# The second layer of a graph network moved into the program of the heads

**Profile.** How to read it: one execution, slowest core, us unless ns; L and a number is a source line. 1 busy time by engine, 2 the same in 40 slices (tenths; PEclk the granted TensorE clock), 3 DMA queues, 4 the chain that set the end, 5 groups by cost and what they waited for, 6 DMA issues and landing times. The chain is left out here.

```text
span 1883.6 us, 25278 instructions
## 1 busy us (share of the span) xinstructions
PE 1763.3 (94%) x8704; PEld 1187.6 (63%) x8704; DVE 1471.8 (78%) x2532; ACT 768.8 (41%) x1176; POOL 74.2 (4%) x59
## 2 busy tenths in 40 slices
PE   7999978899999999999999999999999999187889
PEld 3444435657668586675857667585766758177449
DVE  8989677878878778778788877877787887879741
ACT  4677044534444353444435434353443434135120
POOL 0000000000000000000000000000000000622300
PEclk9999989899999999999999999999999999598899
DMA  7452121222342231412234142222414222310001
GB/s 261 136 150 69 38 68 65 76 87 61 93 122 71 76 107 55 129 53 92 78 101 121 43 129 54 93 79 76 137 18 127 70 76 87 131 34 1 31 28 68
DMA packets 131330, 159.52 MB, mean 85 GB/s; under 512 B 23144, under 2 KB 98712, under 8 KB 128416
## 3 DMA queue, kind: packets, MB, share of 16 engines
q1 hardware_dynamic: 130192, 155.21, 27.2%
q10 hardware_dynamic: 1040, 3.15, 0.4%
HBM read 151.41 MB, written 6.92 MB: 84 GB/s over the span
## 5 line engine op out<-in xcount | busy, mean ns | idle before, releaser
L1188 PE MATMUL ps<-p_high,xh 128*128 128x512 f16 x720 | 273.6, 380 | 2.2 <-DVE work L666 2.0
L1188 PE MATMUL ps<-p_low,xh 128*128 128x512 f16 x720 | 273.4, 380 | 0.0
L1188 PE MATMUL ps<-p_high,xl 128*128 128x512 f16 x720 | 273.2, 379 | 0.0
L1091 PE MATMUL ps<-dst_hot,src_hot 128*128 128x512 f16 x1024 | 223.7, 381 | 11.8 <-ACT ones L864 6.2
L1208 PE MATMUL ps<-z_high,w_high 128*128 128x512 f32 x576 | 225.7, 392 | 4.7 <-DVE w_low L674 3.1
L1208 PE MATMUL ps<-z_low,w_high 128*128 128x512 f32 x576 | 224.2, 389 | 0.0
L1208 PE MATMUL ps<-z_high,w_low 128*128 128x512 f32 x576 | 224.2, 389 | 0.0
L1091 PEld LDWEIGHTS ps<-dst_hot,src_hot 128*128 128x128 f16 x1024 | 100.3, 98 | 134.6 <-DVE src_hot L504 6.5
L1221 PE MATMUL ps<-w_high,h_high 128*128 128x512 f32 (+1 forms) x768 | 153.3, 342 | 3.6 <-DVE w_low L679 3.6
L1221 PE MATMUL ps<-w_low,h_high 128*128 128x512 f32 (+1 forms) x768 | 149.6, 337 | 0.0
L1221 PE MATMUL ps<-w_high,h_low 128*128 128x512 f32 (+1 forms) x768 | 149.3, 337 | 0.0
(11 more groups left out here) (235 smaller groups left out, 2971.9 us busy)
## 6 DMA issues: line engine op xcount, KB each, us to landing
w_raw<-in_L_gnn_W_dram SPq DMA_DIRECT2D x196, 384.0 KB, 3.7
wv<-in_L_gnn_W_dram SPq DMA_DIRECT2D x48, 384.0 KB, 3.6
mask_half<-mask_dram SPq DMA_DIRECT2D x16, 1024.0 KB, 7.9
as_row<-logit_rows SPq DMA_DIRECT2D x18, 512.0 KB, 5.1
ab_rows<-ab_dram SPq DMA_DIRECT2D x17, 512.0 KB, 5.2
arow<-in_L_gnn_a_src_dram SPq DMA_DIRECT2D x8, 384.0 KB, 4.5
arow<-in_L_gnn_a_dst_dram SPq DMA_DIRECT2D x8, 384.0 KB, 5.7
xt<-in_x_dram ACTq DMA_DIRECT2D x1, 3072.0 KB, 21.9
```

Source lines behind the costliest of these rows:

```text
L1091: mm = pe.matmul(ps[:, b, :], src_hot[:, c % RING, b * P:(b + 1) * P], dst_hot[:, c % RING, :], start=(j == 0), stop=(j == CG - 1))
L1188: mm = pe.matmul(bank[(k + 1) % 2], a[:, s, kk], b[j][:, s, :], start=(s == 0 and n == 0), stop=(s == NT - 1 and n == 2))
```

**Old kernel.**

- time, median of 3: 1886.32 us (1885.65 to 1887.08)
- profiled execution, its own time: 1885.52 us
- its span: 1883.6 us
- PE busy: 1763.3 us (94%)
- DVE busy: 1471.8 us (78%)
- ACT busy: 768.8 us (41%)
- POOL busy: 74.2 us (4%)

**Computes.**

```python
def gat_layer(x, W, a_s, a_d, b, edge_index, concat):   # layer 1: 8 heads of 768, layer 2: 1 head of 768
    h = (x @ W).reshape(n, H, C)
    alpha_s, alpha_d = einsum('nhc,hc->nh', h, a_s), einsum('nhc,hc->nh', h, a_d)
    e = leaky_relu(alpha_s[src] + alpha_d[dst], 0.2)
    e = exp(e - segment_max(e, dst)[dst])
    msg = h[src] * (e / segment_sum(e, dst)[dst])[:, :, None]
    return segment_sum(msg, dst) + b

h = maximum(layernorm(x), 0)
h2 = gat_layer(elu(gat_layer(h, W1, ...)), W2, ...)
x = x + h2                                   # x1
h = maximum(layernorm(x), 0)                 # x2
dinv = rsqrt(degree(dst) + 1)                # each node also has a loop to itself
out = x + segment_sum((h @ Wg)[row] * dinv[row] * dinv[col], col) + bg
```

**Modification.** The three programs of the second layer become tails of the programs of the heads, on the same engines. The last half-head no longer makes the weights of a next half-head; it loads h2's first half, the masks and x, takes the first half's row sums, splits its h2, takes maxima over the first 512 sources and adds b2 to x. The last h2 product goes bank by bank, with a copy after each. Attention runs by source tile, four target tiles at a time, then two, then one and one. GpSimd does nothing in the tail; its low parts and biases go to DVE. Some terms of the exponents go from DVE to ACT (`negated_terms`, two ACT passes per step beside the exponential and the high part). The layernorm roots are taken in batches of 4, 2 and 2 tiles. The convolution's PSUM results are read by ACT and DVE without a copy between. The diff, cut:

```diff
+        LAST_BUT_ONE = (W1_AT, W2_AT, P_AT, 12, 13, None, None)
+        LAST = (W1_AT, W2_AT, {}, NT * KT, 12, None, None)
+        END = 2 * H - 2
...
+        REDUCTIONS = [(kind, t) for t in range(DT) for kind in ("as", "ad")]
+        REDUCTIONS += [("first", t) for t in range(NT)]
+        REDUCTIONS += [("as", t) for t in range(DT, NT)]
+        REDUCTIONS += [("second", t) for t in range(DT)]
+        REDUCTIONS += [("ad", t) for t in range(DT, NT)]
+        REDUCTIONS += [("second", t) for t in range(DT, NT)]
...
+        def load_first_half(sp):
+            sp.wait_ge(m_z, (END + 1) * KT + S)
+            sp.wait_ge(m_store, 16 + S)
+            sp.dma_start(hraw[:].rearrange("p t d -> p (t d)"), h2_dram.rearrange("p b c -> p (b c)")).then_inc(t_h, 16)
+            sp.wait_ge(m_terms, (END + 2) * NT + S)
+            sp.dma_start(b2row[:], b2.partition_broadcast(P)).then_inc(t_b2, 16)
...
+        def load_masks(sp):
+            sp.wait_ge(m_z, (END + 2) * KT + S)
+            sp.wait_ge(m_top, (END + 2) * DT + S)
+            for f in range(2):
+                sp.dma_start(mask2[:, f * DT:(f + 1) * DT, :], mask_dram[f]).then_inc(t_mask, 16)
...
+        def early_tail_step(dve, t):
+            if 1 <= t <= DT:
+                if t == 1:
+                    dve.wait_ge(t_h, 16)
+                    dve.wait_ge(m_a2, 32)
+                for kind in ("as", "ad"):
+                    reduction(dve, kind, t - 1)
+            if t == DT + 1:
+                source_columns(dve, 0)
+            if 8 <= t < 8 + DT:
+                h2_low(dve, t - 8)
+                if t == 8:
+                    dve.wait_ge(t_asr, 16)
+                    dve.wait_ge(t_mask, 32)
+                for n in range(2):
+                    reduction(dve, "first", 2 * (t - 8) + n)
+            if 10 <= t <= 12:
+                if t == 10:
+                    dve.wait_ge(t_b2, 16)
+                    dve.wait_ge(t_x, 16)
+                for n in range(2 * (t - 10), 2 * (t - 10) + (2 if t < 12 else 4)):
+                    dve.tensor_tensor(xt2[:, n, :], xt2[:, n, :], b2row[:], ALU.add).then_inc(t_xb, 1)
...
+        def exponent2(dve, n):
+            if n == 0:
+                dve.wait_ge(t_abp, 2)
+                dve.tensor_scalar(ta2[:, 0, :], ps[:, 7, :], lc2[:, 0, 0:1], 0.0, ALU.add, ALU.min).then_inc(t_steep, 1)
+                dve.wait_ge(t_steep, 1)
+                dve.wait_ge(t_tb, 1)
+                dve.scalar_tensor_tensor(out=ta2[:, 0, :], in0=tb2[:, 0, :], scalar=-1.0, in1=ta2[:, 0, :],
+                                         op0=ALU.mult, op1=ALU.max).then_inc(t_expo, 1)
+                return
+            dve.wait_ge(t_tb, 2 * n + 1)
+            dve.tensor_tensor(ta2[:, n % 2, :], ta2[:, n % 2, :], tb2[:, n % 2, :], ALU.min).then_inc(t_expo, 1)
...
+        def vector_tail(dve):
+            for t in range(DT, NT):
+                dve.wait_ge(t_raw, (2, 3, 5, 6)[t - DT])
+                reduction(dve, "as", t)
+            source_columns(dve, 1)
+            dve.wait_ge(t_row, 1)
+            for t in range(DT):
+                reduction(dve, "second", t)
+            score_maxima(dve, 0)
+            reduction(dve, "ad", DT)
+            for n in range(2 * NT):
+                exponent2(dve, n)
+                if n == 0:
+                    reduction(dve, "ad", DT + 1)
+                elif n <= DT:
+                    h2_low(dve, DT + n - 1)
+                    if n <= 2:
+                        reduction(dve, "ad", DT + 1 + n)
+                    else:
+                        if n == 3:
+                            dve.wait_ge(t_rowk, 1)
+                        for t in range(2 * n - 2, 2 * n):
+                            reduction(dve, "second", t)
+                        if n == 4:
+                            score_maxima(dve, 1)
+                if n >= 1:
+                    weights2_low(dve, n - 1)
+                weights2(dve, n)
+                if n >= NT:
+                    add_loops(dve, n - NT)
+                if n in (NT + 1, NT + 2):
+                    x1_made(dve, n - NT - 1)
+            weights2_low(dve, 2 * NT - 1)
+            for t in (2, 3):
+                x1_made(dve, t)
+            for t in range(4):
+                x1_stats(dve, t)
+                counts_low(dve, 2 * t)
+                counts_low(dve, 2 * t + 1)
+            variance(dve, 0, 4)
+            for t in (4, 5):
+                x1_made(dve, t)
+            inverse_root(dve, 0, 4, 1, 1)
+            dve.wait_ge(t_deg, 1)
+            dve.tensor_copy(root[:, 0, NT:2 * NT], ps[:, 0, 0:2 * NT].rearrange("p (t o) -> p t o", o=2)
+                            [:, :, 0:1].rearrange("p t o -> p (t o)")).then_inc(t_dk, 1)
+            x1_made(dve, 6)
+            inverse_root(dve, NT, 2 * NT, 2, 6)
+            dve.wait_ge(t_rs, 11)
+            dve.tensor_scalar(dinv[:, 0, :], root[:, 5, NT:2 * NT], XS, None, ALU.mult).then_inc(t_rs, 1)
+            dve.tensor_scalar(dinv[:, 1, :], root[:, 5, NT:2 * NT], 1.0 / XS, None, ALU.mult).then_inc(t_rs, 1)
+            x2_scales(dve, 0, 4, 13)
+            for s in range(4):
+                x2_normed(dve, s, 14)
+                if s >= 1:
+                    x2_low(dve, s - 1)
+            x1_stats(dve, 4)
+            x1_stats(dve, 5)
+            variance(dve, 4, 6)
+            x2_low(dve, 3)
+            inverse_root(dve, 4, 6, 3, 15)
+            x2_scales(dve, 4, 6, 20)
+            x2_normed(dve, 4, 21)
+            x2_normed(dve, 5, 21)
+            x2_low(dve, 4)
...
+            for n in range(2 * KT):
+                hf, k = divmod(n, KT)
+                dve.wait_ge(g_zh, n + 1)
+                dve.tensor_tensor(z3l[:, k, hf * HALF:(hf + 1) * HALF], ps[:, k if hf == 0 else 6 + k % 2, :],
+                                  f32(z3h[:, k, hf * HALF:(hf + 1) * HALF]), ALU.subtract).then_inc(g_zl, 1)
...
+        def early_scalar_step(act, t):
+            if t == 7:
+                act.wait_ge(m_zt, (END + 2) * KT + S)
+                act.wait_ge(m_den, END + 2 + S)
+                act.dma_start(xt2[:], x.rearrange("(t p) d -> p t d", p=P)).then_inc(t_x, 16)
+                act.wait_ge(m_z, (END + 2) * KT + S)
+                act.wait_ge(m_terms, (END + 2) * NT + S)
+                act.wait_ge(t_h, 16)
+            if 7 <= t < 7 + DT:
+                h2_high(act, t - 7)
+            if t == 7 + DT:
+                h2_extra(act, 0)
...
+        def scalar_tail(act):
+            for b in range(6):
+                act.wait_ge(t_bank, b + 1)
+                if b == 0:
+                    act.wait_ge(m_zl, (END + 2) * KT + S)
+                    act.wait_ge(m_hl, (END + 2) * KT + S)
+                act.activation(work[:, b, :], h2ps[:, b, :], ACT.Copy).then_inc(t_raw, 1)
+            act.wait_ge(t_raw, 6)
+            for t in range(DT, NT):
+                h2_high(act, t)
+            h2_extra(act, 1)
+            act.wait_ge(t_row, 1)
+            act.wait_ge(t_red, reduced("second", DT - 1))
+            act.activation(asx[:], ps[:, 5, :], ACT.Copy).then_inc(t_rowk, 1)
+            negated_terms(act, 0)
+            act.activation(abr[0][:, 1, :], ps[:, 6, :], ACT.Copy).then_inc(t_abk, 1)
+            for n in range(2 * NT):
+                hf, s = divmod(n, NT)
+                act.wait_ge(t_expo, n + 1)
+                act.activation(ta2[:, n % 2, :], ta2[:, n % 2, :], ACT.Exp, scale=1.0 if n == 0 else -1.0).then_inc(t_exp, 1)
+                if n == 0:
+                    act.activation(abr[0][:, 0, :], ps[:, 7, :], ACT.Copy).then_inc(t_abk, 1)
+                if n + 1 < 2 * NT:
+                    negated_terms(act, n + 1)
+                act.wait_ge(t_p, n + 1)
+                act.activation(p2h[hf][:, s, :], tb2[:, n % 2, :], ACT.Copy).then_inc(t_ph, 1)
+            for s in range(NT):
+                counts_high(act, s)
+            act.wait_ge(t_rs, 1)
+            square_roots(act, 0, 4)
+            act.wait_ge(t_dk, 1)
+            square_roots(act, NT, 2 * NT)
...
+        def last_h2_tile(pe):
+            i = KT - 1
+            pe.wait_ge(m_hl, 2 * H * KT + S)
+            pe.wait_ge(m_w2l, 2 * H * KT + S)
+            for b in range(6):
+                for t in range(DT):
+                    lo, hi = max(t * D, b * 512), min((t + 1) * D, (b + 1) * 512)
+                    if lo < hi:
+                        for a, w in ((hh, w2h), (hh, w2l), (hl, w2h)):
+                            mm = pe.matmul(h2ps[:, b, lo - b * 512:hi - b * 512], a[:, i % 3, t * P:(t + 1) * P],
+                                           w[:, i % 2, lo - t * D:hi - t * D], start=False, stop=True,
+                                           skip_group_check=True)
...
+        def second_rows(pe):
+            def row(out, columns):
+                for t in range(DT):
+                    mm = pe.matmul(out[:, t * P:(t + 1) * P], columns[:, t:t + 1].to_broadcast([P, P]), ident[:],
```

(239 more changed lines are left out.)

793 lines of the change are left out of this document (274 added, 519 removed).

**Outcome.** The edit saved 3.2% of the run time.

| | before | after |
|---|---|---|
| time, median | 1886.42 us | 1824.69 us |
| profiled execution, its own time | 1885.52 us | 1827.1 us |
| its span | 1883.6 us | 1825.3 us |
| PE busy | 1763.3 us | 1761.5 us (97%) |
| DVE busy | 1471.8 us | 1390.8 us (76%) |

The ratio is 0.9677, 95% interval 0.9665 to 0.9689: 61.7 us faster. The forecast was 1828 us. TensorE is busy for 1.8 us less only; the rest of the 58.3 us by which the span shrank is idle time of TensorE that is gone. (The profiled execution of the kernel after was 2.4 us slower than the median, so its trace shows 58.3 us of the 61.7.)

A forecast was written before the change was run, and what follows sets the result against it. TensorE's long waits were taken to set the end, 63.9 us in four. 40 us from these, 8 from shorter waits and 10 from the clock sum to 58 us, so 1828 us, range 1812 to 1846.

The forecast's parts named there:

- The chain after the last h2 bank: Between the last h2 product and attention: copy, row sum, maxima, score steps, rows and first weight take 11 us instead of 40.9.
- The 15.3 us wait for x1: Before attention's second half: shrinks to about 13 us, as DVE has about 17 us of work against TensorE's 8 us tile.
- The 7.7 us for the normalized rows: TensorE's wait for the normalized rows: all 7.7 us should vanish behind attention's last tile.
- 8 us more from shorter waits: The shorter waits between the four long ones: 8 us more gained, beside 40 us from the long ones.
- DVE runs at its own pace without GpSimd: A 512-wide DVE operation, 1216 ns beside GpSimd, took 688 in the heads; pays for inherited low parts, not counted again.
- The clock gives back 10 us: Whole tail: TensorE's low clock comes back in part, 10 us taken from 4.9 and 5.0 us in two stretches.
- The way to end slower: Last half-head: 5 MB of loads stall TensorE 25 us, inherited DVE work costs 40 us; near 1892 us; slower 0.04.

**Why the prediction was right, and where its steps were not.**

The main cause: the kernel is 61.7 us faster because TensorE's idle time in the second layer is gone, 76.2 us of waits before against 15.0 us after, and not because it computes faster (busy 1763.3 and 1761.5 us). Two things did most of it. Taking GpSimd out of the second layer of the kernel before, and nothing else, gave 24.7 us: the wait for the row sums fell from 34.8 to 16.7 us, since one of DVE's 16 row sums took 2062 to 2112 ns beside GpSimd and 947 to 960 ns with GpSimd out. Doing the tail's early work in the last half-head is worth 26.8 us in the kernel after: with it moved behind, the wait for the row sums was 31.0 us, 12.7 of them a row's trip through DRAM that the kernel before did not make, so of the 61.7 us the early work holds less than 26.8. Two orders on DVE carry further waits: with x1 of the first tiles made behind all weights the kernel lost 12.5 us, with the layernorm roots in one batch 10.0 us. These prices, each uncertain by some 3 to 4 us, were taken from different kernels and overlap; that they can be added was not tried. What the copy of h2 bank by bank, the ACT terms and the direct reads of PSUM are worth alone was not tried either.

- *The chain after the last h2 bank costs 11 us where 40.9 were.* The mechanism was right, the size not: the waits for the row sums and the maxima went from 34.8 and 6.1 us to 1.3 and 3.5, 36.1 us less where 29.9 were forecast. The 11 us were meant to hold the wait for the first weights too, which the 40.9 did not: it was 5.4 us before and is 4.6. From the end of the last h2 product (1609.7 us) to the first product of attention (1624.5) pass 14.8 us; TensorE makes rows for 5.4 of them and waits for 9.4.
- *The 15.3 us wait for x1 shrinks only to 13, for x1, statistics and low counts queue on DVE.* This step failed. The waits are 3.2 and 0.4 us. The forecast overlooked why the wait was there: DVE made x1 of target tile 0, which frees TensorE's banks, only at the last of the weights' 16 steps. The change makes x1 of tiles 0 and 1 behind the tenth and eleventh step; put back behind the weights, the wait was 17.3 us. The low counts were reckoned at the 1274 ns of the kernel before and took 661 ns; they now read uint16 counts in place of f32, and it is not GpSimd's absence, for with GpSimd taken out of the kernel before they still took 1220 ns. ACT does pace the weights, as forecast (DVE waits 13.9 us for its terms), but TensorE waits only 4.9 us for their high parts and 1.7 for the low ones.
- *The 7.7 us for the normalized rows vanish behind attention's last tile.* Right, and by taking the layernorm roots in batches: with one batch 6.2 us were back, and with GpSimd taken out of the kernel before 7.3 us were left.
- *8 us more from shorter waits.* The smaller waits went from 12.3 to 6.6 us: 5.7 us, most of it the 5.5 us wait for a copy out of PSUM inside the convolution.
- *DVE runs at its own pace without GpSimd, which pays for what it inherits and is not counted again.* The operations did go from 1216 to 690 ns, but the pace paid for more than that: 24.7 us in the kernel before, net of all the work DVE took over. In the sum this gain was hidden in the waits' terms, as overlap. "SBUF — State Buffer" of the Trainium skill (Who interferes with whom) says that a DVE instruction with two SBUF inputs contends with a GpSimd instruction that reads SBUF. The traces agree: 16 subtractions on GpSimd in the kernel after took DVE's product from 690 to 892 ns, though that cost only 5.5 us there, with an interval that touches that of the kernel after.
- *The clock gives back 10 us.* This step failed: PE's busy time fell by 1.8 us. The forecast multiplied busy time by the mean clock of 40 us stretches. From 1700 to 1740 us that gave 5.0 us, but the clock was at 0.50 where TensorE worked for 2.21 us of 10 and at 0.93 to 1.00 where it worked: by stretches of 10 us the loss was 2.4 us. And what was lost is still lost: from 1580 us on, busy time times missing clock adds up to about 13 us before and about 12 us after (an estimate from stretches of 10 us of both traces). The long waits before had little work beside them, while shorter ones after stand beside nearly full stretches at 0.83 and 0.85, and around the 128 products of two columns at 1695 us the clock is at 0.84 and 0.81.
- *The way to end slower: the masks and x compete with the weights and DVE stalls TensorE.* The sum had nothing for it, and it is there: 11.3 us of DVE, 5.1 us of TensorE, against the 25 of that forecast. With x loaded two steps later it was 0.8 us, and the kernel 4.9 us faster, and much of that seems to come by the clock rather than by waits (PE's busy time 5.6 us shorter, all waits 2.0 us, in one profiled execution of each). "Trainium Kernel Development and Optimization" of the Trainium skill (Key Constraints) says that transfers issued from different engines' queues run on the same 16 DMA engines; the traces agree, as a transfer of 1 MB of masks landed in 12.2 us (median of two) beside x and in 6.4 us without it.

So the terms missed in both directions: 61.2 us of waits gone against 48 forecast, 5.1 us of new stalls against none, 1.8 us of the clock against 10. The sum, 57.9 us by the traces (61.7 by the medians), is close to the forecast 58 because the misses cancel, which is luck.

**What to carry to other kernels.**

Before a wait is put down to too much work, look at where its producer stands in its engine's program: x1 was late by its place, and the move of two calls was worth 12.5 us. Price an engine that shares DVE's stretch by taking it out alone: DVE took over what kept GpSimd busy for 72 us and still ended 24.7 us earlier. When work moves ahead into a full stage, follow its transfers too, and order them by who needs them first: 3 MB that nobody needed yet cost 4.9 us. Price a low clock only by the stretches in which TensorE works: 61.2 us of waits went, and the busy time fell by 1.8.

**What was unexpected of the hardware.**

A subtraction of 128x768 on GpSimd beside busy DVE took 2343 to 2381 ns, while the same on DVE alone took 953 ns. The granted clock fell to 0.84 and 0.81 around 128 products of two columns, in stretches where PE reads as busy for 9.64 and 10.00 of 10 us, so the busy time alone doesn't tell that the clock will hold. What brings it down there stays open: in the kernel after with x1 of the first tiles made behind all weights the same products ran at 1.00, behind a stretch in which TensorE had waited for nothing. In that same kernel TensorE worked for less than 3 us from 1660 to 1680 us, the clock was at 0.72 and then 0.50 (1.2 GHz), and the next 10 us, 9.87 of them busy, were granted 0.76.
